# A depth stream whose small matmuls are issued in two halves per tile

**Trace summary.** How to read it: one execution, slowest core, us unless ns; L and a number is a source line. 1 busy time by engine, 2 the same in 40 slices (tenths; PEclk the granted TensorE clock), 3 DMA queues, 4 the chain that set the end, 5 groups by cost and what they waited for, 6 DMA issues and landing times. The chain is left out here.

```text
span 3493.9 us, 93989 instructions
## 1 busy us (share of the span) xinstructions
PE 3087.6 (88%) x35840; PEld 1716.5 (49%) x35940; DVE 2048.4 (59%) x3914; ACT 1579.3 (45%) x2852; POOL 1500.7 (43%) x1277
## 2 busy tenths in 40 slices
PE   7949998689499999897899998999999899999996
PEld 4524435255244444353555555555555555555554
DVE  4742225355322222256778777877777787777774
ACT  2512225256122222254555655665565565555563
POOL 4714432122144444334454444544454454454441
PEclk9959999699699999998999999999999999999998
DMA  2011100000354444101111111111211121111110
GB/s 69 1 38 37 55 19 1 0 0 1 84 128 114 114 118 124 43 13 30 28 33 45 45 33 45 36 36 27 51 45 26 35 49 37 29 45 45 26 33 32
DMA packets 57715, 154.62 MB, mean 44 GB/s; under 512 B 13281, under 2 KB 28290, under 8 KB 49634
## 3 DMA queue, kind: packets, MB, share of 16 engines
q1 hardware_dynamic: 57314, 149.01, 16.9%
HBM read 95.94 MB, written 2.69 MB: 28 GB/s over the span
## 5 line engine op out<-in xcount | busy, mean ns | idle before, releaser
L1290 POOL TENSOR_TENSOR arena<-arena 128x512 f32<-128x512 f32 x384 | 487.7, 1270 | 822.0 <-DVE arena L1233 821.9
L1178 ACT ACTIVATE arena<-ps 128x512 f32<-128x512 f32 x960 | 553.4, 595 | 301.0 <-PE ps L1016 175.0
L791 POOL TENSOR_TENSOR arena<-arena 128x512 f32<-128x512 f32 (+1 forms) x288 | 364.1, 1264 | 438.0 <-DVE arena L765 406.7
L765 DVE TENSOR_TENSOR arena<-ps,arena 128x512 f32<-128x512 f32 (+1 forms) x288 | 199.1, 691 | 582.5 <-PE ps L629 580.3
L670 ACT ACTIVATE arena<-ps 128x512 f32<-128x512 f32 (+1 forms) x288 | 171.8, 596 | 601.8 <-PE ps L627 601.8
L1009 PE MATMUL ps<-arena 128*128 128x512 f32 x768 | 415.2, 623 | 18.0 <-DVE arena L1233 11.7
L1294 POOL TENSOR_TENSOR arena<-arena,rs 128x512 f32<-128x512 f32 x384 | 400.3, 1043 | 67.2 <-DVE rs L1217 67.2
L1204 DVE TENSOR_REDUCE n<-arena 128x8 f32<-128x512 f32 x384 | 257.9, 672 | 201.5 <-ACT arena L1148 198.4
L1148 ACT ACTIVATE arena<-ps 128x512 f32<-128x512 f32 x384 | 228.6, 595 | 268.1 <-PE ps L1009 265.5
L627 PE MATMUL ps<-arena 128*128 128x512 f32 (+1 forms) x576 | 297.8, 599 | 19.5 <-DMA arena<-cw_M 19.5
L635 PE MATMUL ps<-arena 128*128 128x512 f32 (+1 forms) x576 | 293.0, 596 | 8.6 <-POOL arena L791 8.6
(11 more groups left out here) (190 smaller groups left out, 4696.4 us busy)
## 6 DMA issues: line engine op xcount, KB each, us to landing
arena<-arena SPq DMA_DIRECT2D x384, 128.0 KB, 2.4
arena<-cw_M SPq DMA_DIRECT2D x32, 768.0 KB, 5.6
arena<-cw_M SPq DMA_DIRECT2D x32, 512.0 KB, 6.2
arena<-in_Wqkv SPq DMA_DIRECT2D x36, 256.0 KB, 3.1
arena<-cw_M SPq DMA_DIRECT2D x8, 1024.0 KB, 7.5
arena<-cw_M SPq DMA_DIRECT2D x32, 256.0 KB, 5.6
arena<-in_M2gu SPq DMA_DIRECT2D x48, 128.0 KB, 2.1
arena<-in_Wlo SPq DMA_DIRECT2D x6, 512.0 KB, 4.0
```

The source lines that it names most:

```text
L791: pool.tensor_tensor(hid[0:ch[k], st % 3, :], gup[0:ch[k], st % 2, :], cwb[r][0:ch[k], j * BT:(j + 1) * BT], ALU.mult).then_inc(s["hid"], 1)
L1178: act.activation(dst, src, ACT.Copy).then_inc(s["ring_ev"], 1)
L1290: pool.tensor_tensor(u, u, ww[:, k, :], ALU.add).then_inc(s["ad"], 1)
```

**Starting point.**

- median of 3 runs: 3472.11 us (3467.57 to 3492.56)
- the profiled execution's own time: 3496.19 us
- its span: 3493.9 us
- mean granted TensorE clock: 0.943
- TensorE matmuls busy: 3087.6 us (88%)
- TensorE weight loads: 1716.5 us (49%)
- VectorE: 2048.4 us (59%)
- ScalarE: 1579.3 us (45%)
- GpSimd: 1500.7 us (43%)
- instructions: 93989

**Reference program.**

```python
def attn_layer(x, Wqkv, qs, ksc, Wo):
    q, k, v = split heads of (x @ Wqkv)
    q = l2norm(q) * qs;  k = l2norm(k) * ksc
    q = q * cos * scale + rotate_half(q) * sin * scale
    k = k * cos / scale + rotate_half(k) * sin / scale
    sim = einsum('bhwie,bhwje->bhwij', bq, bk2) * QK_SCALE    # 32 queries, 64 keys a window
    attn = softmax(where(mask, -max, sim), -1)
    return einsum('bhwij,bhwje->bhwie', attn, bv2) @ Wo
for i in range(6):
    x = attn_layer(shift_tokens(x), ...) + x
    x = ffn_layer(shift_tokens(x), ...) + x
```

**Patch.** The kinds sim, pv, pt and ot get two parts each, with slots of their own. The second pt part now stands a segment later than the first, the second ot part likewise; pv part 0 reads what pt part 0 brought and pv part 1 what pt part 1 brought; other projections and transposes stand between the parts. The slots of tr part 0, fdown and out move. ScalarE's copies follow the same slots. No product, transpose or copy is added or taken away.

```diff
-            ("qk", 0, 1), ("sq", 0, 1), ("tr", -1, 0), ("n2", 0, 1), ("mul", -1, 1), ("fg", -8, 0), ("fdown", -9, 0),
-            ("uw", 0, 1), ("pv", -3, 0), ("fxf", -7, 0), ("fstt", -8, 0), ("out", -3, 0), ("ad", 0, 1),
-            ("qk", 0, 2), ("sq", 0, 2), ("v", 0, 1), ("fin", -7, 0), ("n2", 0, 2), ("tr", -1, 1), ("mul", -1, 2),
-            ("fg", -8, 1), ("uw", 0, 2), ("fstt", -8, 1), ("fstat", -7, 0), ("ot", -3, 0), ("shift", 1, 0),
-            ("fres", -9, 0), ("ad", 0, 2),
-            ("qk", 0, 3), ("sq", 0, 3), ("sim", -2, 0), ("fg", -8, 2), ("tr", -1, 2), ("n2", 0, 3), ("mul", -1, 3),
+            ("qk", 0, 1), ("sq", 0, 1), ("pt", -3, 1), ("n2", 0, 1), ("mul", -1, 1), ("fg", -8, 0), ("pv", -3, 0),
+            ("tr", -1, 0), ("fdown", -9, 0), ("uw", 0, 1), ("fxf", -7, 0), ("fstt", -8, 0), ("ad", 0, 1),
+            ("qk", 0, 2), ("pv", -3, 1), ("sq", 0, 2), ("v", 0, 1), ("fin", -7, 0), ("out", -3, 0), ("n2", 0, 2),
+            ("tr", -1, 1), ("mul", -1, 2), ("fg", -8, 1), ("uw", 0, 2), ("fstt", -8, 1), ("fstat", -7, 0),
+            ("ot", -3, 0), ("shift", 1, 0), ("fres", -9, 0), ("sim", -2, 0), ("ad", 0, 2),
+            ("qk", 0, 3), ("sq", 0, 3), ("ot", -3, 1), ("sim", -2, 1), ("fg", -8, 2), ("tr", -1, 2), ("n2", 0, 3),
+            ("mul", -1, 3),
...
             elif kind == "sim":
-                pe.wait_ge(s["ring_ev"], SLACK + ring_no(L, ("tr", J, 3)) + 1)
-                pe.wait_ge(s["lot"], SLACK + T)
+                if k == 0:
+                    pe.wait_ge(s["ring_ev"], SLACK + ring_no(L, ("tr", J, 3)) + 1)
+                    pe.wait_ge(s["lot"], SLACK + T)
...
-                for c in range(8):
+                for c in range(4 * k, 4 * k + 4):
...
-                mm.then_inc(s["sim"], 1)
+                if k:
+                    mm.then_inc(s["sim"], 1)
             elif kind == "pt":
-                for half in range(2):
-                    pe.wait_ge(s["lex"], SLACK + T + 1)
-                    pe.wait_ge(s["ring_ev"], SLACK + ring_no(L, ("pt", J, half)) - 1)
...
+                pe.wait_ge(s["lex"], SLACK + T + 1)
+                pe.wait_ge(s["ring_ev"], SLACK + ring_no(L, ("pt", J, k)) - 1)
...
             elif kind == "pv":
-                pe.wait_ge(s["ring_ev"], SLACK + ring_no(L, ("pt", J, 1)) + 1)
-
-                pe.wait_ge(d[f"ve{t}"], 64 * (L * (TL // 4) + J // 4) + 64)
+                pe.wait_ge(s["ring_ev"], SLACK + ring_no(L, ("pt", J, k)) + 1)
+                if k == 0:
+                    pe.wait_ge(d[f"ve{t}"], 64 * (L * (TL // 4) + J // 4) + 64)
                 carry_wait(pe)
-                for c in range(8):
+                for c in range(4 * k, 4 * k + 4):
...
-                mm.then_inc(s["lo_mm"], 1)
+                if k:
+                    mm.then_inc(s["lo_mm"], 1)
```

More of the change, by code:

```diff
@@ L946, in program @@
         FULL = 12
-        PARTS = {"tr": 1, "v": 1, "pt": 2, "ot": 2}
+        RING = ("tr", "v", "pt", "ot")
         def due(turn, kind, lag):
@@ L961, in program @@
                     continue
-                for part in range(PARTS.get(kind, 0)):
-                    ring_at[(kind, tile, k + part)] = len(ring_at)
+                if kind in RING:
+                    ring_at[(kind, tile, k)] = len(ring_at)
                 if kind == "wo":
@@ L1028, in stream_pe @@
             elif kind == "sim":
-                pe.wait_ge(s["ring_ev"], SLACK + ring_no(L, ("tr", J, 3)) + 1)
-                pe.wait_ge(s["lot"], SLACK + T)
[L1031 to L1036, removed]
-                for c in range(8):
+                if k == 0:
+                    pe.wait_ge(s["ring_ev"], SLACK + ring_no(L, ("tr", J, 3)) + 1)
+                    pe.wait_ge(s["lot"], SLACK + T)
+                    if J == 0:
+                        pe.wait_ge(s["blk"], SLACK + DEEP)
+                    for par in range(2):
+                        pe.matmul(ps[4 + par][:, :], identb[:, :],
+                                  maskb[:, 0 if t else 1, :, :].rearrange("p h j -> p (h j)"),
+                                  start=True, stop=False)
+                for c in range(4 * k, 4 * k + 4):
                     for w in range(4):
@@ L1049, in stream_pe @@
                                            start=False, stop=(c == 7))
-                mm.then_inc(s["sim"], 1)
+                if k:
+                    mm.then_inc(s["sim"], 1)
             elif kind == "pt":
-                for half in range(2):
-                    pe.wait_ge(s["lex"], SLACK + T + 1)
-                    pe.wait_ge(s["ring_ev"], SLACK + ring_no(L, ("pt", J, half)) - 1)
[L1055 to L1060, removed]
+                pe.wait_ge(s["lex"], SLACK + T + 1)
+                pe.wait_ge(s["ring_ev"], SLACK + ring_no(L, ("pt", J, k)) - 1)
+                bank = ring_bank(("pt", J, k))
+                for c in range(4):
+                    cc = 4 * k + c
+                    mm = pe.transpose(bank[:, c * TT:(c + 1) * TT], pflat[J % 2][:, 128 * cc:128 * cc + 128], ident)
+                mm.then_inc(s["ring_mm"], 1)
             elif kind == "pv":
-                pe.wait_ge(s["ring_ev"], SLACK + ring_no(L, ("pt", J, 1)) + 1)
-                pe.wait_ge(d[f"ve{t}"], 64 * (L * (TL // 4) + J // 4) + 64)
+                pe.wait_ge(s["ring_ev"], SLACK + ring_no(L, ("pt", J, k)) + 1)
+                if k == 0:
+                    pe.wait_ge(d[f"ve{t}"], 64 * (L * (TL // 4) + J // 4) + 64)
                 carry_wait(pe)
-                for c in range(8):
+                for c in range(4 * k, 4 * k + 4):
                     for w in range(4):
@@ L1074, in stream_pe @@
                                            vals[lo:lo + 64, g // 2, 64 * c:64 * c + 64], start=True, stop=True)
-                mm.then_inc(s["lo_mm"], 1)
+                if k:
+                    mm.then_inc(s["lo_mm"], 1)
             elif kind == "ot":
[L1077 to L1084, removed]
+                pe.wait_ge(s["lot"], SLACK + T + 1)
+                pe.wait_ge(s["ring_ev"], SLACK + ring_no(L, ("ot", J, k)) - 1)
+                bank = ring_bank(("ot", J, k))
+                for c in range(4):
+                    cc = 4 * k + c
+                    mm = pe.transpose(bank[:, c * TT:(c + 1) * TT], lotok[:, 128 * cc:128 * cc + 128], ident)
+                mm.then_inc(s["ring_mm"], 1)
             elif kind == "wo":
@@ L1164, in stream_act @@
             elif kind in ("tr", "v", "pt", "ot"):
[L1166 to L1178, removed]
+                four = slice(4 * (k % 2), 4 * (k % 2) + 4)
+                bank = ring_bank((kind, J, k))
+                act.wait_ge(s["ring_mm"], SLACK + ring_no(L, (kind, J, k)) + 1)
+                if kind == "v":
+                    dst, src = vo[:, 2 * t + k, :], bank[:, :]
+                elif kind == "tr":
+                    dst = qT[:, t % 2, four, :] if k < 2 else kT[:, four, t * TT:(t + 1) * TT]
+                    src = by_four(bank[:, :])
+                else:
+                    dst = (ptl if kind == "pt" else oT)[:, four, :]
+                    src = by_four(bank[:, :])
+                act.activation(dst, src, ACT.Copy).then_inc(s["ring_ev"], 1)
             elif kind == "fback":
```

**Outcome.** Change in run time: -0.8%.

The changed kernel took 3444.55 us, median of 6 runs (3443.47 to 3458.85), against 3472.62 us for the kernel before in the same job: a ratio of 0.992 with a 95% interval of 0.9897 to 0.9943. The range held it; the forecast of 3429 us was 16 us too low, and the gain of 28 us is two thirds of the 43 us foreseen.

A forecast was written before the change was run, and what follows sets the result against it. The prediction took TensorE, the busiest engine, to bound the depth stream. 43 us of stalls plus 10 of ring waits minus 10 of new costs gave 43 us, from 3472 to 3429 us, range 3390 to 3475.

The forecast's parts named there:

- TensorE bounds the stream: In the depth stream TensorE is busiest, 365.63 of 400 us; time comes back only in its idle 34 us, some 8.5%.
- Some 60% of the 71.6 us of stalls go: In the 128-instruction score and value runs, halving lets instruction supply catch up: 43 us of 71.6 us saved.
- Half of 20 us of ring waits go: At the paired transposes through two ring banks, pulling pairs apart halves TensorE's waits for ScalarE's copies: 10 us saved.
- Ten us come off: On TensorE, extra changes between small and large matmuls, plus new waits, cost 10 us of the gain.
- The wait foreseen: A later value run sometimes delays VectorE's normalised output, with the first score half right behind it; within the 10 us deducted.
- The strongest rival: Stalls only move and TensorE waits for the later output, 0.3 us per tile: 3500 us; no separate chance given.

**Why the prediction was right, with its terms mis-sized.**

The main cause of the gain: TensorE no longer runs out of instructions inside its value runs of 128 small matmuls, where it had stalled for 44.3 us, and, apart from that, no longer meets ScalarE at the paired transposes. The kernel went from 3472.62 to 3444.55 us (ratio 0.992). With only the pairs set apart the ratio was 0.9959, 14 us; with the value runs halved as well, but the score runs whole, it was 0.9845, 54 us. Halving the score runs on top gives the change as made and costs 26 us of that. That the stalls are late instructions shows in the traces of all eight kernels: in each of their 226 stalls a 16 KB block on the instruction queue had landed 1.15 to 1.64 us before TensorE went on.

Point by point:

1. TensorE bounds the stream and time comes back only where it stands still. This held: its matmuls take 378.80 us in a stretch of 400 instead of 365.63.

2. Some 60% of the 71.6 us of stalls go, 43 us. The mechanism was right, the size was not. In the changed kernel 0.6 us of them are left up to 3400 us. With the runs whole again and all else as changed, 64.7 us came back. And some cost more than their idle time: after a stall of 1.96 us the granted clock fell to 0.69 and 0.74 in the next two stretches and three groups of matmuls took 1.7 us longer. Over windows of 400 us between 2000 and 3200 us the clock was 0.98, 0.97 and 0.98 before and 0.99 three times after. One to two hundredths of some 1,750 us is 18 to 35 us, an estimate that the two digits make coarse. The prediction had no term for it. Not every stall had this price: with the values whole and the scores in halves the value runs stalled for 38.2 us, and the clock over the same windows was 0.99.

3. Half of 20 us of ring waits go, 10 us. They fell from 21.4 to 1.4 us. The kernel with the pairs apart alone gained 14 us. The two parts of the change do not add: with the halves alone and the pairs together the kernel was slower than before, 3496.8 us (ratio 1.0057), with 32.5 us of waits before the transposes of the probabilities. TensorE reached the pairs sooner, before ScalarE had emptied the banks. Even so the waits that came were less than the stalls that went: all waits from 1640 to 3400 us were 107 us against 125 before. What made the kernel slower is time outside the waits, such as the price of cutting the scores, told in the next point.

4. Ten us come off for changes between small and large matmuls and for new waits. This is the step that failed. Stalls (71), ring waits (20) and clock (an estimated 18 to 35) together gave back 109 to 126 us of TensorE's time, the kernel only 28, so some 81 to 98 us were spent again. The wait foreseen, at the normalised output and the first half of the scores, did not come up. Three others did.

The first is the third projection. It shares a bank with the first and has to wait until VectorE has read that. Before, a whole value run stood ahead of it; now only half of one does. Changed kernel, timeline of VectorE and TensorE (start, length, line).

```profile
2651.13 0.68 DVE L1228 TENSOR_TENSOR arena<-ps,arena 128x512 f32<-128x512 f32 x1
2651.73 0.68 DVE L1232 TENSOR_TENSOR arena<-ps,arena 128x512 f32<-128x512 f32 x1
```

```profile
2650.35 0.86 PE L1073 MATMUL ps<-arena 64*32 64x64 f32 x64
2651.14 0.66 PE L1017 MATMUL ps<-cst,arena 128*128 128x128 f32 x4
2652.55 1.10 PE L1010 MATMUL ps<-arena 128*128 128x512 f32 x2 [0.76 <-DVE arena L1232]
```

VectorE's two products (lines 1228 and 1232) end at 2652.41 and the projection starts at 2652.55, 0.76 us after TensorE was free. There were 40 such waits, 30.7 us; a turn with neither a stall nor feed-forward work (from one start of the output projection to the next) went from 16.12 us, in half of ten such turns and longer in the rest, to 16.89 us, the median of twenty. That this is the cause was tested: with VectorE's sum moved behind those two products, and TensorE's order untouched, 2 waits were left and the kernel took 3426.37 us, 19 us less by the ratios.

The second is the price of cutting the scores. A whole small run of 128 instructions occupies 1.41 us up to the next start in the kernel before, a half 0.79 us (2650.35 to 2651.14), so two halves take 0.17 us more; and the projection that now stands between the score halves takes 0.96 us there instead of 0.86. From the first output transposes to the end of the transposes behind the scores, a turn without stalls takes 4.29 us with the scores whole and 4.67 us in the changed kernel (medians), 4.21 and 4.60 us where the values are whole. Over 96 turns that is some 36 us. It fits the measured times: halving only the scores ended 25 us of their stalls and gained nothing, and leaving them whole brought 26 us although TensorE then waited more, 98.6 us against 82.5 from 1640 to 3380 us. Cutting the values shows no such price: from the first transposes of the probabilities to the first output transposes such a turn takes 7.21 us with the values whole and 7.22 us with them in halves and the projection's wait removed, new waits at the output transposes included. Their second half stands right ahead of the value projection, which uses part of the array too, so it adds no further change back to the whole array. The Trainium skill says in TensorEngine Tiling (Array Packing), Key Properties, that a change of tiling mode drains the engine; the trace agrees with 0.79 us for a half where half of 1.41 is 0.71, but by turns only the cut of the scores has a net price.

The third is the end of the loop, once a layer: TensorE waits 4.3 to 4.8 us for issue there, where before it waited 3.1 to 3.7; some 5 us in all, seen in the traces and not tested. Together: 30.7 us of the new wait, 5 us of shorter waits of the projections for issue, 5 us at the loop's end, some 9 us at other places and 36 us for the cut of the scores are about 85 us, within the 81 to 98.

5. The strongest rival, that stalls follow the number of instructions and only move, was wrong. With the values whole and the scores halved the value runs stalled for 38.2 us, with both whole for 37.5; with scores whole and values halved the score runs stalled for 12.1 us, less than the 27.3 of before. Length is not all, though: with the two value halves only one group of transposes (0.65 us) apart, 23.1 us of stalls remained and the kernel took 3463.39 us (ratio 0.9941). At 1.45 us apart, in the kernel with VectorE's sum moved, 10.0 us remained; at 2.44 us apart, in the changed kernel, where the new wait is part of the pause, none did up to 3400 us. What stands between two runs has to be long enough.

So the time was inside the range because removals and costs were both much too small, and their errors nearly cancelled: 43 + 10 - 10 was foreseen, and 109 to 126 minus 81 to 98 happened. That the time came so near was luck.

**What to carry to other kernels.**

A wait put down to issue inside a dense run of tiny matmuls can be ended by splitting the run, if enough goes between (here 2.44 us ended it, 1.45 us left a part); price it with the slower matmuls that follow some of the stalls too, not with its idle time alone. Split one run at a time: here values in halves were worth 40 us and scores in halves cost 26, which no wait showed; compare the length of whole turns, not the waits alone. When work is moved from ahead of an instruction that shares a buffer with another engine, look at how long that engine had been done: the value run had hidden 0.8 us of VectorE's lateness, and moving 1.5 us of VectorE's unhurried work behind the urgent one brought 19 us.

**What the runs showed of the hardware.**

- Instructions can fail to keep up with TensorE: runs of 128 small matmul instructions at 11 ns each stopped for 0.2 to 2.3 us, at the same places of every layer, in all kernels with whole runs. The page of the kernel before shows 284 packets of 4.65 MB on the instruction queue, 16 KB each, and one of them landed 1.15 to 1.64 us before the end of every stall, 226 in eight kernels. The Trainium skill, in Runtime: NRT & Kernel Launch, Instruction fetch mechanics, describes refills in blocks of 16 KiB or 256 instructions and says that the pace of issue hides them. The block size agrees with the page of the profile; the hiding does not hold for these runs, with 71.6 us of stalls. The same section says that a taken branch out of the fetched pages stalls the engine, and the wait of 4.3 to 4.8 us at each end of the loop is in line with that.
- Some stalls of under 2 us were followed by stretches at the lower clock level (granted clock 0.69 after 1.96 us without matmuls); others, as the 38.2 us of value stalls with the scores in halves, hardly changed the clock of windows of 400 us, 0.99. With values in halves, or with the changed kernel, such stretches are left only at the end of the loop between 2000 and 3200 us.
- Cutting a run of small matmuls cost 0.38 us of TensorE's time a turn where work of the whole array stands on both sides of both halves, and nothing net where the second half stands beside other work on part of the array.
